# Two half groups of up kept in SBUF, and the turn of up's maxima put ahead of the second pass

## The chip, the cores and the metric

The kernel runs on one core of a Trainium2 chip, as one program with one launch. The metric is the device time of that core in microseconds, the median of the runs of one kernel. Engines are called as in the profile: PE (TensorE matmul, with PEld its weight loads), ACT (ScalarE), DVE (VectorE), POOL (GpSimd), SP (SyncE, which issues the DMAs).

## The reference

A language model's block on 2 sequences of 2048 tokens, width 256: embedding rows plus a low-rank term, a layer norm with chunked linear attention, and a layer norm with a quantised feed-forward part of inner width 768. The change lies in the feed-forward part alone:

```python
def act_qdq(x):
    qmax = 2.0 ** (ACT_BITS - 1) - 1.0          # ACT_BITS = 16
    scale = jnp.maximum(jnp.max(jnp.abs(x)) / qmax, 1e-12)
    return jnp.clip(jnp.round(x / scale), -qmax - 1.0, qmax) * scale
...
x = act_qdq(x)
up = act_qdq(x @ lpbq_dequant(w_up).T)
gate = act_qdq(x @ lpbq_dequant(w_gate).T)
sig = fixed_qdq_u16(jax.nn.sigmoid(gate))
gate = act_qdq(gate * sig)
o = act_qdq(gate * up)
return o @ lpbq_dequant(w_down).T
```

What matters: each `act_qdq` needs the largest magnitude of the whole tensor (4096 tokens by 768) before its first element can be quantised. So there are five places at which everything waits for one number: the scales of x, gate, up, silu (gate * sig) and the product.

## The kernel before, in words

The 4096 tokens are 32 tiles of 128. The feed-forward part goes by GROUPS = 8 groups of four tiles (512 tokens). A group of an inner product is MF = 6 blocks of 128 x 512, each in a PSUM bank of its own: blocks 0 to 2 lie in `scores_ps`, 3 to 5 in `side_ps`. Three blocks are a half group (SET = 3, HALF = 1536 columns), so there are HALVES = 16 halves, numbered 0 to 15; the even ones lie in `scores_ps`, the odd ones in `side_ps`. The fourth bank of each tile is free; `turn_bank`, the one of `side_ps`, is used for finding maxima. SBUF: `big` holds 16 halves in f32, `quant` 16 halves in int16, `xregion` the input x in two f16 parts. `big` is filled by gate and then silu and the product, so there is no room for up, and up is computed twice.

The order of the work:

- **Gate** (PE `gate_group`, ACT `keep`, DVE `set_max`): all 16 halves of gate go to `big`.
- **Up, first pass** (PE `up_group`, L1529): PE computes up only for its maxima. DVE's `up_half` (L1151) reads each half from PSUM, writes a maximum a row and adds SET to `up_seen`, which frees the banks for PE. In the same time ACT (`gate_half`), POOL and DVE make silu out of gate.
- **The scale of up**: after the maximum of half 15, DVE reduces all maxima (`largest_per_row`, L852) and tells PE. PE turns that column into a row (`turn_maxima`, L1240, a transpose into `turn_bank`), DVE takes the largest (L837), PE spreads it over the partitions (`spread_pick`, L1244), and DVE computes the scale (L856 to L858, `scale_ready` 3). All engines run in program order; on DVE a product of silu (L1169) and a maximum (L1148) lie between these steps.
- **Up, second pass** (PE `up_again_group`, L1542): the same products once more. ACT's `up_half` (L758) reads a half from PSUM, quantises it with the scale of up to int16 in `u16[c % 2]` (these lie in `gate_hi` and `gate_lo`, free by then) and adds SET to `up_taken`, which frees the banks. ACT's `silu_half` (L766) quantises silu once the silu scale is there (`scale_ready` 4). DVE's `product_half` (L1189) multiplies the two (L1196) and takes the maximum of the product (L1148).
- **The scale of silu** is found in the same way; its turn and spread stand in PE's program behind the third block of group 1 (`n == 1 and m == SET - 1`), that is behind half 2 of the second pass.
- **The scale of the product**, again the same, and then **down**: the product as int16, as two f16 parts, 24 matmuls a part on PE for each half, and out.

In the second pass PE's order before the change is: half 0 (starts once `up_seen` shows half 14 read), block 3 of half 1, block 4's place with the turn of up's maxima behind block 3 and the spread behind block 4, block 5, half 2, turn and spread for silu, half 3, eight spare products (`keep_warm`, L1257, whose results nobody reads), halves 4 to 15, thirty spare products, turn and spread for the product.

On ACT the order of the second pass is: `up_half` 0 and 1, a wait for `scale_ready` 4, then silu 0, silu 1, up 2, silu 2, up 3 and so on to silu 14, up 15, silu 15. `up_half(c)` waits for half c on PE and for the product c - 2 on DVE, whose int16 buffer it writes. On DVE it is product c, then the maximum of c - 1; only at the end the maximum of 14 stands ahead of product 15.

Of the kernel before, what the change touches and what calls it, by code (L numbers as in the profile page):

```python
# [30 lines left out]
P = 128  # L31
# [14 lines left out]
def lm_tower(nc, x, base, lora_a, lora_b, wq, wk, wv, wo, norm_w, w_gate, w_up, w_down, out):  # L46
# [27 lines left out]
    with ExitStack() as ctx:  # L74
# [25 lines left out]
        top = sb("top", [P, 4])  # L100
        pick = sb("pick", [P, 4])
        scales = sb("scales", [P, 32])
        idx = sb("idx", [P, TILES], I32)
        table_loader = sb("table_loader", [P, 1])
        idx_slot = sb("idx_slot", [P, GT], I32)
        stats6 = sb("stats6", [P, 2, 6])
        meanvar = sb("meanvar", [P, 2, 2, 2])
        vareps = sb("vareps", [P, 2, 2])
        rstd = sb("rstd", [P, 2, 2])
        ssq = sb("ssq", [P, H])  # L110
        denom2 = sb("denom2", [P, H])
        meansq = sb("meansq", [P, 2, H])
        onorm = sb("onorm", [P, 2, H])

        big_at = [0]

        def in_big(shape):
# [8 lines left out]
            if len(shape) == 1:  # L126
                return v
            return v.rearrange(f"p ({' '.join(names)}) -> p {' '.join(names)}",
                               **{c: k for c, k in zip(names[1:], shape[1:])})

        h_all = in_big([TILES, D])
        base_ring = in_big([GT, D])
# [168 lines left out]
        up_again_done = sem("up_again_done")  # L301
        up_taken = sem("up_taken")
        gate_done = sem("gate_done")
        gate_kept = sem("gate_kept")
# [295 lines left out]
        def _(act):  # L600
# [153 lines left out]


            act.wait_ge(scale_ready, 3)

            def up_half(q, c):  # L758

                hold_on_constant(act)  # L760
                act.wait_ge(up_again_done, q * (SLOTS * SET) + (c + 1) * SET)
                half_wait(act, prod_ready, q, c - 2)
                copy(u16[c % 2].rearrange("p (m n) -> p m n", n=GW), mlp_banks(c % 2 * SET, SET), C_UP
                     ).then_inc(up_taken, SET)
# [57 lines left out]
        def _(dve):  # L822
# [366 lines left out]
            def product_half(q, s):  # L1189
                c = s  # L1190
                if fixed(q) and SLOTS * q + c == HALVES - 1:
                    half_max(q, c - 1, prod_ready, prod_max)
                if half_due(q, c):
                    half_wait(dve, silu_quantised, q, c)
                    dve.wait_ge(up_taken, q * (SLOTS * SET) + (c + 1) * SET)
                    dve.tensor_tensor(half_of(big, q, c), half_of(quant, q, c), u16[c % 2], ALU.mult  # L1196
                                      ).then_inc(prod_ready, 1)
                if half_due(q, c - 1) and not (fixed(q) and SLOTS * q + c == HALVES - 1):
                    half_max(q, c - 1, prod_ready, prod_max)
# [34 lines left out]
        def _(pe):  # L1234
# [307 lines left out]
            def up_again_group(n):  # L1542
                for m in range(MF):
                    if fixed(n) and n == 0:
                        pe.wait_ge(up_seen, (GROUPS - 1) * MF + m + 1)
                    else:
                        pe.wait_ge(up_taken, n * MF + (m + 1 - MF))
                    project(n, m, up_hi, up_lo, up_again_done)
                    if fixed(n) and n == 0 and m == SET:
                        turn_maxima(1, turn_bank)  # L1550
                    if fixed(n) and n == 0 and m == SET + 1:
                        spread_pick(1, turn_bank)
                    if fixed(n) and n == 1 and m == SET - 1:
                        spread_largest()

            up_again_group(0)
            up_again_group(1)
            keep_warm(8, scores_ps[:, SET], up_hi[:, 0, 0:P], up_hi[:, 0, 0:GW])
            with pe.Fori(2, GROUPS) as k:
                up_again_group(k)  # L1560
            keep_warm(30, scores_ps[:, SET], up_hi[:, 0, 0:P], up_hi[:, 0, 0:GW])
            spread_largest()
# [66 lines left out]
```

## Time and profile before

| | |
|---|---|
| median of 3 runs | 610.84 us (609.76 to 615.15) |
| the profiled execution | 610.35 us, of which the span from its first to its last instruction is 608.5 us |
| PE busy | 556.5 us (91%) |
| DVE busy | 446.3 us (73%) |
| ACT busy | 330.9 us (54%) |
| POOL busy | 251.0 us (41%) |
| mean granted clock of TensorE | 0.969 of full speed |

The times of the stages by the timeline of this execution: attention to 320 us, gate from 325 to 391, the first pass of up with silu to 464, the second pass with the product to 536, down to 608. The rows below carry time from the start of the span. A clock of 1.00 is 2.4 GHz and one of 0.50 is 1.2 GHz. Busy time of PE is modelled: back to back matmuls overlap in it, so that the distance between two starts says more than the duration of one.

### The profile page before, as it was taken

What the parts mean: (1) busy time and instruction counts of PE and PEld (TensorE: products, weight loads), DVE (VectorE), ACT (ScalarE), POOL (GpSimd) and SP (SyncE); (2) the same over time, 40 slices, a digit from 0 to 9 for tenths busy, and PEclk for the clock granted to TensorE, in tenths of its full rate; (3) what the DMA queues carried; (4) which work ended last, traced back from release to release, by engine and by line L of the source; (5) the groups of instructions that cost most, each with busy time, mean ns of one, the idle gap of its engine ahead of it and who ended that gap; (6) DMA issues with size and microseconds to landing.
All of it is one profiled execution on the core that took longest, in us unless ns stands there. A gap on an engine that the chain in (4) does not pass through costs nothing.

```text
span 608.5 us, 11655 instructions
## 1 busy us (share of the span) xinstructions
PE 556.5 (91%) x3992; PEld 367.4 (60%) x3992; DVE 446.3 (73%) x850; ACT 330.9 (54%) x487; POOL 251.0 (41%) x315
## 2 busy tenths in 40 slices
PE   2578999999999999999778999998988999989997
PEld 2246877777777777787563444443333444458886
DVE  3678888888787888888873455579999898945542
ACT  0323444444444444444234665599997677769870
POOL 7145887777787777765430000035554000000000
PEclk9579999999999999999978999999999999989999
DMA  7000111110111010100000000000000000022543
GB/s 248 13 19 11 37 37 37 32 30 26 35 35 35 27 34 26 35 27 19 19 18 1 0 0 0 2 1 0 1 0 1 0 1 0 0 70 76 161 131 117
DMA packets 18956, 20.71 MB, mean 34 GB/s; under 512 B 2760, under 2 KB 17648, under 8 KB 18928
## 3 DMA queue, kind: packets, MB, share of 16 engines
q1 hardware_dynamic: 16368, 16.02, 8.2%
q0 software_dynamic: 2560, 4.33, 2.8%
q8 instruction: 16, 0.26, 0.2%
q14 instruction: 12, 0.10, 0.1%
HBM read 11.95 MB, written 8.39 MB: 33 GB/s over the span
## 4 chain that ended last, share of the span: by engine, by line
PE 65%; issue 11%; DVE 11%; POOL 8%; ACT 4%; DVEq 1%; POOLq 0%; ACTq 0%
PE side_ps L1439 9%; PE scores_ps L1504 4%; PE side_ps L1424 3%; PE scores_ps L1509 3%; PE scores_ps L1505 3%; PE side_ps L1504 3%; PE side_ps L1509 3%; PE side_ps L1505 3%; PE side_ps L1481 3%; POOL big L596 3%; PE scores_ps L1347 3%; PE side_ps L1366 2%; PE side_ps L1432 2%; PE side_ps L1592 2%; PE side_ps L1593 2%
## 5 line engine op out<-in xcount | busy, mean ns | idle before, releaser
L602 ACT ACTIVATE big<-side_ps 128x256 f16<-128x256 f32 (+5 forms) x169 | 66.4, 410 | 88.9 <-PE side_ps L1432 29.3
L602 ACT ACTIVATE quant<-big,scales 128x1536 int16<-128x1536 f32 (+3 forms) x50 | 75.4, 1511 | 13.3 <-DVE scales L858 13.3
L602 ACT ACTIVATE big<-side_ps,scales 128x256 f32<-128x256 f32 x96 | 38.8, 472 | 46.5 <-PE side_ps L1313 45.6
L567 POOL TENSOR_TENSOR onorm<-meansq,minus_half 128x8 f32<-128x8 f32 x32 | 53.0, 1658 | 24.5 <-DVE meansq L1074 24.5
L1439 PEld LDWEIGHTS side_ps<-big 128*128 128x128 f32 x512 | 61.4, 196 | 0.0
L1439 PE MATMUL side_ps<-big 128*128 128x33 f32 x512 | 61.4, 275 | 0.0
L1148 DVE TENSOR_REDUCE absmax<-big 128x1 f32<-128x1536 f32 (+1 forms) x32 | 55.7, 1745 | 0.1
L982 DVE TENSOR_SCALAR big<-big,meanvar,rstd 128x256 f32 (+1 forms) x64 | 39.6, 619 | 14.2 <-POOL rstd L573 8.0
L1347 PE MATMUL scores_ps<-big 32*128 32x128 f32 x512 | 43.9, 317 | 0.0
L1045 DVE TENSOR_TENSOR big<-scores_ps,xregion 128x512 f32<-128x512 f32 x64 | 43.3, 679 | 0.0
L589 POOL TENSOR_SCALAR gate_hi<-quant 128x512 f32<-128x512 int16 x15 | 9.3, 620 | 79.7 <-ACT quant L602 77.4
L1504 PE MATMUL scores_ps<-xregion,up_hi 128*128 (+1 forms) x96 | 36.5, 380 | 3.8 <-DVE up_absmax L1155 2.3
L1504 PE MATMUL side_ps<-xregion,up_hi 128*128 (+1 forms) x96 | 36.5, 380 | 2.8 <-DVE up_absmax L1155 2.8
L602 ACT ACTIVATE xregion<-quant 128x1536 f16<-128x1536 int16 (+3 forms) x27 | 32.8, 1214 | 7.7 <-PE side_ps L1598 3.9
L1505 PE MATMUL scores_ps<-xregion,up_lo 128*128 (+1 forms) x96 | 36.4, 379 | 0.0
L1505 PE MATMUL side_ps<-xregion,up_lo 128*128 (+1 forms) x96 | 36.4, 379 | 0.0
L527 POOL DMA_INDIRECT big<-in_L_tok_base_weight,idx_slot x32 | 33.9, 1058 | 5.9 <-issue 4.7
L652 ACT ACTIVATE big<-side_ps 128x264 f32<-128x264 f32 x32 | 12.5, 391 | 43.6 <-PE side_ps L1439 43.6
L527 POOL DMA_INDIRECT big<-in_L_tok_lora_A,idx_slot x32 | 30.2, 944 | 9.8 <-issue 9.8
L1347 PEld LDWEIGHTS scores_ps<-big 32*128 32x128 f32 x512 | 31.5, 185 | 4.6 <-issue 0.5
L1211 DVE TENSOR_TENSOR xregion<-quant,xregion 128x1536 f16<-128x1536 int16 x16 | 15.3, 958 | 25.7 <-ACT xregion L602 25.6
L552 POOL TENSOR_TENSOR rstd<-vareps,minus_half 128x1 f32<-128x1 f32 x32 | 18.1, 566 | 38.0 <-DVE vareps L976 37.4
(181 smaller groups left out, 1462.5 us busy)
## 6 DMA issues: line engine op xcount, KB each, us to landing
h_kept<-big SPq DMA_DIRECT2D x32, 128.0 KB
xregion<-h_kept SPq DMA_DIRECT2D x8, 512.0 KB, 3.9
out_h<-xregion SPq DMA_DIRECT2D x16, 256.0 KB, 2.4
xregion<-in_L_ffn_w_up SPq DMA_DIRECT2D x1, 768.0 KB
xregion<-in_L_ffn_w_gate SPq DMA_DIRECT2D x1, 768.0 KB
xregion<-in_L_ffn_w_down SPq DMA_DIRECT2D x1, 768.0 KB
big<-in_L_tok_base_weight,idx_slot POOLq DMA_INDIRECT x32, 2.9
big<-in_L_tok_lora_A,idx_slot POOLq DMA_INDIRECT x32, 2.4
```

Of the source, the lines that this page charges most:

```text
L527: pool.indirect_dma_start(dst[:, n], None, table, bass.IndirectOffsetOnAxis(ap=idx_slot[:, n:n + 1], axis=0)).then_inc(gathered[n], 16)
L567: pool.tensor_tensor(onorm[:, c % 2], meansq[:, c % 2], minus_half[:], ALU.pow).then_inc(onorm_ready, 1)
L596: pool.tensor_tensor(big[:, share], big[:, share], share_gate, ALU.mult).then_inc(share_ready, 1)
L602: return act.activation(dst, src, ACT.Copy, scale=scale)
L982: dve.tensor_scalar(dst[:, c % 2:c % 2 + 1], h_all[:, at(g * GT + c, 1), :], meanvar[:, c % 2, which, 0:1], rstd[:, c % 2, which:which + 1 ...
L1045: dve.tensor_tensor(probs[:, (u - 1) % 2, r].rearrange("p r n t -> p r (n t)"), scores_ps[:, r, 0:NG * P], causal.rearrange("p (r n) -> p ...
L1148: dve.tensor_reduce(absmax[:, at(q * SLOTS + c, 1)], half_of(big, q, c), AX.X, ALU.max, apply_absolute_value=True).then_inc(done, 1)
L1347: last = pe.matmul(scores_ps[:, r, n * P:(n + 1) * P], qkt_ring[rows, (u - 1) % GT, NG + n], qkt_ring[rows, (u - 1) % GT, n], start=True, ...
L1439: last = pe.matmul(lo_bank[:, h * DV:(h + 1) * DV], probs[:, c % 2, h % HG, h // HG], v_ring[:, c % GT, h], start=False, stop=(h == H - 1) ...
L1504: pe.matmul(bank, hi[:, k, cols], xh[:, k, xs], start=(k == 0), stop=False)
L1505: pe.matmul(bank, lo[:, k, cols], xh[:, k, xs], start=False, stop=False)
L1509: last = pe.matmul(bank, hi[:, k, cols], xl[:, k, xs], start=False, stop=(k == KD - 1))
```

## The change

The last two halves of up (14 and 15) are no longer computed twice. Once DVE has read their maxima, ACT copies each from PSUM to a new SBUF tile `up_kept` in f32 and signals `up_set_kept`; later ACT's `up_half` quantises them from there. PE's second pass ends after half 13. PE's first half of the second pass now waits for the first of these copies, and half 1 for the second one. Turn and spread of up's maxima stand ahead of the whole second pass, behind eight spare products. The spare products at the end of the second pass become 45 instead of 30. On DVE the maximum of the product's half 14 goes behind product 15. To make room, five small tiles of the attention stage (stats6, ssq, denom2, meansq, onorm; 60 f32 columns) move to the head of `big`, so that everything of the attention stage in `big` begins 240 bytes later.

```diff
+        up_kept = sb("up_kept", [P, 2, HALF])
-        stats6 = sb("stats6", [P, 2, 6])
-        ssq = sb("ssq", [P, H])
-        denom2 = sb("denom2", [P, H])
-        meansq = sb("meansq", [P, 2, H])
-        onorm = sb("onorm", [P, 2, H])
...
+        stats6 = in_big([2, 6])
+        ssq = in_big([H])
+        denom2 = in_big([H])
+        meansq = in_big([2, H])
+        onorm = in_big([2, H])
         h_all = in_big([TILES, D])
...
             run_halves(act, gate_half)
 
+            for p in range(2):
+
+                act.wait_ge(up_seen, (HALVES - 1 + p) * SET)
+                copy(up_kept[:, p].rearrange("p (m n) -> p m n", n=GW), mlp_banks(p * SET, SET)
+                     ).then_inc(up_set_kept, 1)
+
             act.wait_ge(scale_ready, 3)
 
             def up_half(q, c):
 
+                if fixed(q) and SLOTS * q + c >= HALVES - 2:
+
+                    act.wait_ge(up_set_kept, SLOTS * q + c - (HALVES - 3))
+                    half_wait(act, prod_ready, q, c - 2)
+                    copy(u16[c % 2], up_kept[:, c % 2], C_UP).then_inc(up_taken, SET)
+                    return
...
             def product_half(q, s):
                 c = s
-                if fixed(q) and SLOTS * q + c == HALVES - 1:
-                    half_max(q, c - 1, prod_ready, prod_max)
...
-                if half_due(q, c - 1) and not (fixed(q) and SLOTS * q + c == HALVES - 1):
+                if half_due(q, c - 1):
                     half_max(q, c - 1, prod_ready, prod_max)
...
                     if fixed(n) and n == 0:
-                        pe.wait_ge(up_seen, (GROUPS - 1) * MF + m + 1)
+                        pe.wait_ge(up_set_kept, m // SET + 1)
                     else:
                         pe.wait_ge(up_taken, n * MF + (m + 1 - MF))
                     project(n, m, up_hi, up_lo, up_again_done)
-                    if fixed(n) and n == 0 and m == SET:
-                        turn_maxima(1, turn_bank)
-                    if fixed(n) and n == 0 and m == SET + 1:
-                        spread_pick(1, turn_bank)
                     if fixed(n) and n == 1 and m == SET - 1:
                         spread_largest()
 
+            keep_warm(8, scores_ps[:, SET], up_hi[:, 0, 0:P], up_hi[:, 0, 0:GW])
+            spread_largest()
             up_again_group(0)
             up_again_group(1)
             keep_warm(8, scores_ps[:, SET], up_hi[:, 0, 0:P], up_hi[:, 0, 0:GW])
-            with pe.Fori(2, GROUPS) as k:
+            with pe.Fori(2, GROUPS - 1) as k:
                 up_again_group(k)
-            keep_warm(30, scores_ps[:, SET], up_hi[:, 0, 0:P], up_hi[:, 0, 0:GW])
+            keep_warm(45, scores_ps[:, SET], up_hi[:, 0, 0:P], up_hi[:, 0, 0:GW])
             spread_largest()
```

## Rows read from the trace of the kernel before

**Rows 1.** Busy by stage: stretch, length, PE, PEld, DVE, ACT, POOL, clock, DMA

```profile
0.00:320.00 320.00, 284.49 (x2482) 220.90 (x2483) 249.71 (x657) 122.98 (x333) 213.38 (x270) 0.95 0.13 38
...
489.00:528.00 39.00, 39.00 (x183) 17.65 (x181) 35.10 (x22) 30.04 (x20) 0.00 (x0) 1.00 0.00 0
...
541.00:608.00 67.00, 62.85 (x575) 55.76 (x572) 28.44 (x48) 45.34 (x32) 0.00 (x0) 1.00 0.35 110
```

**Rows 2.** Timeline of DVE between the passes: start, duration, line, what

```profile
464.77 0.17 DVE L852 TENSOR_REDUCE maxima<-up_absmax 128x1 f32<-128x16 f32 x1
...
466.10 0.28 DVE L837 TENSOR_REDUCE top<-side_ps 1x1 f32<-1x128 f32 x1
```

**Rows 3.** Timeline of PE, first pass's end to half 4

```profile
459.03 0.59 PE L1509 MATMUL side_ps<-xregion,up_hi 128*128 x2
...
460.02 0.39 PE L1504 MATMUL scores_ps<-xregion,up_hi 128*128 128x512 f16 x1 [0.40 <-DVE up_absmax L1155]
...
467.28 0.38 PE L1244 MATMUL side_ps<-top,ones 1*128 1x1 f32 x2
...
467.59 0.39 PE L1504 MATMUL side_ps<-xregion,up_hi 128*128 128x512 f16 x1
...
470.29 0.39 PE L1504 MATMUL scores_ps<-xregion,up_hi 128*128 128x512 f16 x1 [1.22 <-ACT gate_hi L602]
...
474.35 0.27 PE L1240 MATMUL side_ps<-ident,maxima 128*1 128x128 f32 x1
...
479.20 1.89 PE L1257 MATMUL scores_ps<-up_hi 128*128 128x512 f16 x8
...
481.33 0.39 PE L1504 MATMUL scores_ps<-xregion,up_hi 128*128 x1 [0.24 <-ACT gate_hi L602]
```

**Rows 4.** Timeline of ACT: a copy of gate, then between the passes

```profile
386.83 1.45 ACT L602 ACTIVATE big<-scores_ps 128x1536 f32<-128x1536 f32 x1 [2.71 <-PE scores_ps L1509]
...
462.92 1.48 ACT L602 ACTIVATE big<-big 128x1536 int32<-128x1536 f32 x1
...
468.69 1.54 ACT L602 ACTIVATE gate_hi<-scores_ps,scales 128x1536 int16<-128x1536 f32 x1 [4.29 <-DVE scales L858]
...
476.11 3.04 ACT L602 ACTIVATE quant<-big,scales 128x1536 int16<-128x1536 f32 x2 [4.44 <-DVE scales L858]
```

**Rows 5.** Groups by line, 489 to 528: count, busy, mean, idle before

```profile
L602 ACT ACTIVATE gate_lo<-side_ps,scales 128x1536 int16<-128x1536 f32 x5 | 7.7, 1541 | 4.4 <-issue 2.6 <-PE side_ps L1509 1.8
```

**Rows 6.** Timeline of DVE at the second pass's end

```profile
523.56 1.76 DVE L1196 TENSOR_TENSOR big<-quant,gate_lo 128x1536 f32<-128x1536 int16 x1 [0.55 <-ACT quant L602]
...
525.23 1.75 DVE L1148 TENSOR_REDUCE absmax<-big 128x1 f32<-128x1536 f32 x1
...
532.44 1.75 DVE L1196 TENSOR_TENSOR big<-quant,gate_lo 128x1536 f32<-128x1536 int16 x1
...
536.08 0.17 DVE L852 TENSOR_REDUCE maxima<-absmax 128x1 f32<-128x16 f32 x1
```

**Rows 7.** Timeline of PE, half 15 to down

```profile
527.95 6.64 PE L1257 MATMUL scores_ps<-up_hi 128*128 128x512 f16 x30
...
536.30 0.27 PE L1240 MATMUL side_ps<-ident,maxima 128*1 128x128 f32 x1 [1.71 <-DVE maxima L852]
...
540.62 0.27 PE L1579 MATMUL scores_ps<-down_hi,xregion 128*128 128x256 f16 x1
...
545.16 0.28 PE L1592 MATMUL scores_ps<-down_hi,xregion 128*128 128x256 f16 x1 [0.43 <-ACT xregion L602]
```

**Rows 8.** Busy time and clock of short stretches, columns as in rows 1

```profile
469.00:470.30 1.30, 0.08 (x2) 0.02 (x2) 1.28 (x1) 1.30 (x2) 0.00 (x0) 1.00 0.00 0
...
534.60:537.00 2.40, 0.33 (x2) 0.14 (x2) 1.89 (x3) 0.00 (x0) 0.00 (x0) 1.00 0.00 0
...
537.00:540.30 3.30, 3.30 (x9) 1.41 (x10) 0.81 (x4) 2.04 (x4) 0.00 (x0) 0.51 0.89 290
...
322.00:325.40 3.40, 3.19 (x9) 1.29 (x10) 2.54 (x7) 1.84 (x3) 0.00 (x0) 0.50 0.00 0
```

More of the change, by code:

```diff
@@ L302, in lm_tower @@
         up_taken = sem("up_taken")
+        up_set_kept = sem("up_set_kept")
         gate_done = sem("gate_done")
```

## The prediction

> **What bounds the kernel now.** I read the views in this order: busy time by stage, the timeline of each engine around the two passes of up, the groups by line of the second pass, and last the clock of short stretches. By stage [rows 1], PE is busy 284.5 of 320 us in attention, all 39.0 us of 489 to 528, where up is computed again, and 62.9 of 67 us in down. In the second pass the next engine is not far: DVE is busy 35.1 of the same 39 us. ACT there waits 4.4 us ahead of its five reads of `side_ps`, for PE [rows 5]. One half costs PE (527.95 - 481.33) / 12 = 3.885 us, from the start of half 4 to the first spare product behind half 15 [rows 3, 7]. It costs DVE a product and a maximum: 525.23 - 523.56 = 1.67 us from one to the next [rows 6], so 3.33 us for two. PE leads by 0.55 us a half, no more.
>
> The places that matter are the three scales. The one of silu is the tightest: PE starts half 2 at 470.29, when ACT has freed the banks, and comes to the turn of silu's maxima at 474.35 [rows 3]. That turn follows the last matmul of half 2 at once, with no wait for DVE in its row. ACT starts on silu at 476.11 [rows 4], 1.76 us behind the turn, and PE starts half 4 at 481.33, which is 5.22 us behind ACT's start: two silus, a product, `up_half` 2 lie between.
>
> **The change, part by part.**
>
> *Two halves fewer on PE.* PE's second pass has 14 halves instead of 16: 2 x 3.885 = 7.77 us less. This is the largest number in the change, and the question is who can use it.
>
> *The two copies on ACT.* A copy of the same shape, f32 from PSUM to f32 in SBUF, takes 1.45 us [rows 4]. ACT ends its last piece of silu at 462.92 + 1.48 = 464.40 and then idles 4.29 us for the scale of up, until 468.69 [rows 4]. Halves 14 and 15 have both been read by 464.77, when DVE reduces all maxima [rows 2]. So the copies run 464.4 to 465.85 and to 467.3, inside that idle time: no cost on ACT. Without that cover they would cost 2.9 us. Later ACT quantises halves 14 and 15 from SBUF instead of PSUM. A copy of silu of the same size and types from SBUF takes (3.04 us for two, started back to back) about as long as the 1.54 us from PSUM [rows 4]: nothing.
>
> *What PE now waits for.* Before, PE began the second pass at 460.02 [rows 3], as soon as DVE had read half 14, and had half 0 and most of half 1 computed when the scale of up came. After, behind the first pass (last row at 459.03 plus 0.43) come eight spare products, 1.89 us by the same eight at 479.20 [rows 3], and then the turn. It needs DVE's maxima at 464.77 + 0.17 = 464.94 [rows 2]. DVE looks for the largest only behind its piece of silu, at 466.1 to 466.38 [rows 2], so the spread is at 466.43, and the next matmul 467.59 - 467.28 = 0.31 us behind it [rows 3]: half 0 starts at 466.74. The first copy is done by then. Half 0 thus starts 6.7 us later than before, and PE stands nearly idle from 461.3 to 466.7. The scale of up itself comes at the same time, since DVE's order is unchanged.
>
> *What is queued behind it.* PE has half 0, 1 and 2 in front of silu's turn. Before, two of them were done while others worked; after, all three lie between the spread and the turn: 3 x 3.885 = 11.66 us, plus 0.17 us for the last result (474.35 - 470.29 is 4.06 against 3.885). At full clock the turn is at 466.74 + 11.66 + 0.17 = 478.57, against 474.35: 4.22 us late. ACT's `up_half` 0 and 1 follow halves 0 and 1 and end well ahead of that, and half 2's banks are free before PE has done half 1, so they add nothing. Behind the turn wait DVE (the largest, the scale), ACT (silu 0), then `up_half` 2, then PE's half 4: all of it shifts by the same amount.
>
> *The clock.* At 534.6 to 537.0 PE does 0.33 us of work in 2.4 us, and the following 3.3 us of steady work are granted 0.51; around 322 us the same, 3.4 us at 0.50. A gap of 1.3 us at 469 left it at 1.00 [rows 8]. The new idle stretch is 5.4 us with two short operations in it, longer than the one that lost the clock. I take a loss: about 3.3 us at half speed, in which 1.65 us of full-speed work is done and 1.65 us is lost. Bounds: none lost; or, if the low clock lasts for twice that row's work behind the idle stretch, 3.3 us. I take 1.65, the value of the nearest rows.
>
> The Trainium skill ("TensorE: Matmul & The Clock Gate", Part 1, on the HAM clock gate) says that the low clock is the default and only activity lifts it, so that an idle PE falls back. By that rule the loss is certain and this sum stands; by the row at 469 alone it would be zero and the sum 1.65 us smaller.
>
> *The stretch between.* From half 4 to half 13 PE sets the pace as before, shifted by 4.22 + 1.65 = 5.87 us. Half 13 would end, before, at 527.95 - 7.77 = 520.18.
>
> *The end of the pass.* Product 13 starts on DVE at 523.56 before [rows 6], and its silu and its up come through the shifted chain: 529.4 after. From there DVE has seven pieces: product 13, maximum 12, product 14, maximum 13, product 15, maxima 14 and 15. Before, they took until the row at 536.08, which is 12.52 us, with waits for halves that PE still computed. After, halves 14 and 15 wait for nothing on PE; ACT needs (1.5 + 1.5) x 2 = 6 us for up 14, silu 14, up 15, silu 15, and product 15 is due on DVE 6.67 us behind product 13. So DVE runs without a gap: 6 x 1.67 + 1.75 + 0.04 = 11.8 us. The new order of maximum 14 and product 15 saves the small wait of a maximum for its own product. Gain: 0.7 us. Of PE's 7.77 us nothing else arrives: behind half 13 DVE alone sets the time.
>
> *45 spare products.* Thirty took 6.64 us, so 45 take 9.96. PE ends half 13 at about 526.1 and the spare ones at 536.0; the turn is at 536.30 - 0.7 + 5.9 = 541.5. They end 5.5 us ahead of it (before: 1.7 us ahead), so they delay nothing and protect nothing either: the clock was lost here before [rows 8] and is lost again. The first matmul of down came 540.62 - 536.30 = 4.32 us behind the turn, and PE waited 0.43 us for ACT at 545.16 [rows 7]. A low clock that lasts into down would cost up to 1.65 us less this 0.43; one that ends sooner gains nothing, for ACT sets the pace there. I take 0.1, bounds 0 and 1.2.
>
> *The moved small tiles.* No instruction is added. Addresses in `big` shift by 240 bytes. No row shows what a start address costs. Bounds: zero, and 1% of the 320 us of attention, 3.2 us, if it did touch the matmuls that read `big`. DMAs are at 0.13 of their time there [rows 1] and run ahead. Taken: zero.
>
> *Sum.* +4.22 + 1.65 - 0.7 + 0.1 = +5.25 us. The profiled execution took 610.35 us, span 608.5 and 1.85 around it; after: 615.6. It lies 0.5 below the median of the runs, which gives 610.84 + 5.25 = 616.1 us. I say 616.0. (One per cent is 6.1 us, about what a measurement of this kernel can tell from no change.)
>
> **The rivals.**
>
> *A, the likeliest, 0.54:* as summed, 615 to 617 us.
>
> *B, the clock holds between the passes, 0.14:* 610.84 + 3.6 = 614.4. For it: eight spare products, and a short gap kept the clock at 469. Against it: the idle stretch is four times that gap.
>
> *C, the low clock lasts longer, in the second pass or into down, 0.13:* half 0 and 1 run slow up to 3.3 us of loss, or down starts slow: 617 to 619. For it: PE comes to both places from a longer idle stretch than any in the old rows. Against: both old losses lasted 3.3 to 3.4 us under load.
>
> *D, the other side: PE's saving arrives whole, 0.08:* the end of the pass goes by PE, and two halves fewer give 7.77 us against the 5.87 of the late turn: 610.84 - 1.9 = 608.9. It decides if DVE could take product and maximum much faster than 1.67 us each once PE and ACT are off PSUM. Against it: 1.67 is the distance in [rows 6], and with it the seven pieces cannot take less than 11.8 us.
>
> *E, the moved tiles slow attention, 0.05:* up to 3.2 us on top: 619.2. For: PE is busy nearly throughout there. Against: nothing but start addresses changes.
>
> *F, that the change doesn't do what it says:* the second pass would keep 16 halves. The loop's bound and ACT's early return make 14 certain; no chance of its own. The rest, 0.06, is spread on both sides.
>
> **How the numbers follow.** The predicted time is A's. The range, 613.0 to 618.8, holds A, B and nearly all of C; outside lie D, E's far end and half of the rest. Chances: over 616.95 us is slower by more than 1%: C and E with the upper part of A, 0.31. Under 604.7 would need D and more: 0.03. Within 1%: 0.66.
>
> **What would show each step.** In the profile after: copies `up_kept` on ACT at 464.4 and 465.9; PE's half 0 at 466.7 and not at 460; clock near 0.5 for some 3 us from about there; silu's turn at 480.2 (478.6 in B); ACT's first silu at 482; half 4 at 487.2; PE busy without a gap to 526; DVE's seven last pieces without a gap to 541.3; the turn of the product at 541.5; down as long as before, 67 us. The prediction is wrong if silu's turn comes ahead of 478, if DVE's pieces come closer than 1.67 us, or if attention's 320 us move.

## The result, and the profile after

The kernel after takes 619.57 us (median of 20 runs, 614.57 to 622.74). The kernel before, timed beside it, takes 613.54 us (median of 20 runs, 608.89 to 616.0). The ratio is 1.0098, with a 95% interval from 1.0069 to 1.0126: the change makes the kernel slower by 1.0%, 6.0 us (4.2 to 7.7 by the interval). The forecast was 0.85%, 5.25 us, in the same direction; but the time lies above the range, which ended at 618.8.

The profiled execution of the kernel after took 619.84 us, with a span of 618.0. That is 9.5 us more than the execution of before, so two single executions overstate the change by more than half. To see where the time lies, cut the span at three rows that every version has:

- **A**, from the start to DVE's reduction of up's maxima,
- **B**, from there to ACT's first copy of silu behind the silu scale,
- **C**, from there to DVE's reduction of the product's maxima,
- **D**, from there to the end of the span.

The four ends in the timeline of the kernel after, from DVE and ACT (start, duration, engine, line, what):

```profile
468.50 0.17 DVE L866 TENSOR_REDUCE maxima<-up_absmax 128x1 f32<-128x16 f32 x1
```

```profile
469.36 1.44 ACT L604 ACTIVATE up_kept<-side_ps 128x1536 f32<-128x1536 f32 x1
...
476.17 1.54 ACT L604 ACTIVATE gate_hi<-scores_ps,scales 128x1536 int16<-128x1536 f32 x1 [5.37 <-PE scores_ps L1521]
...
485.42 3.04 ACT L604 ACTIVATE quant<-big,scales 128x1536 int16<-128x1536 f32 x2 [3.82 <-DVE scales L872]
```

```profile
532.87 1.76 DVE L1208 TENSOR_TENSOR big<-quant,gate_lo 128x1536 f32<-128x1536 int16 x1 [0.55 <-ACT quant L604]
...
539.53 1.75 DVE L1208 TENSOR_TENSOR big<-quant,gate_lo 128x1536 f32<-128x1536 int16 x1
...
544.64 0.17 DVE L866 TENSOR_REDUCE maxima<-absmax 128x1 f32<-128x16 f32 x1
```

So A is 468.50, against 464.77 [rows 2]; B is 485.42 - 468.50 = 16.92, against 476.11 - 464.77 = 11.34 [rows 2, 4]; C is 544.64 - 485.42 = 59.22, against 536.08 - 476.11 = 59.97 [rows 4, 6]; D is 618.0 - 544.64 = 73.36, against 72.42. The parts that the change touches add 5.58 - 0.75 + 0.94 = 5.77 us, close to the 6.0 of the timed runs. The other 3.73 us of the two profiles lie in A. Besides the moved tiles A holds only the eight spare products (463.19) and the start of ACT's first copy (468.03), and DVE's row of maxima waits for neither; e1 below shows that the difference arises ahead of 60 us.

PE in the kernel after, between the passes:

```profile
463.19 1.89 PE L1269 MATMUL scores_ps<-up_hi 128*128 128x512 f16 x8
...
468.72 0.27 PE L1252 MATMUL side_ps<-ident,maxima 128*1 128x128 f32 x1 [3.64 <-DVE maxima L866]
...
470.05 0.58 PE L1256 MATMUL side_ps<-top,ones 1*128 1x1 f32 x2 [1.05 <-DVE top L851]
...
470.56 0.61 PE L1516 MATMUL scores_ps<-xregion,up_hi 128*128 128x512 f16 x1
...
475.89 0.38 PE L1516 MATMUL side_ps<-xregion,up_hi 128*128 128x512 f16 x1
...
479.77 0.38 PE L1516 MATMUL scores_ps<-xregion,up_hi 128*128 128x512 f16 x1
...
483.66 0.27 PE L1252 MATMUL side_ps<-ident,maxima 128*1 128x128 f32 x1
...
490.64 0.39 PE L1516 MATMUL scores_ps<-xregion,up_hi 128*128 x1 [0.24 <-ACT gate_hi L604]
```

These answer to [rows 3]. The eight spare products run at once, then PE waits 3.64 us for DVE's maxima and 1.05 us for the largest. Half 0 starts at 470.56 and half 1 at 475.89, 5.33 us later, where half 1 and half 2 take 3.88 each (479.77 - 475.89). The clock of those stretches, and of the start of down (stretch, its length, PE, PEld, DVE, ACT, POOL busy, clock, DMA share, GB/s):

```profile
464.90:468.50 3.60, 0.18 (x1) 0.00 (x0) 3.53 (x5) 3.51 (x4) 2.50 (x3) 1.00 0.00 0
470.60:473.30 2.70, 2.70 (x8) 1.00 (x8) 2.53 (x7) 0.20 (x1) 1.25 (x1) 0.50 0.00 0
473.30:476.00 2.70, 2.70 (x14) 1.17 (x12) 2.70 (x3) 0.00 (x0) 0.00 (x0) 0.96 0.00 0
545.30:549.20 3.90, 3.59 (x10) 1.65 (x11) 1.06 (x5) 2.21 (x4) 0.00 (x0) 0.50 0.81 263
549.20:553.30 4.10, 4.10 (x26) 2.98 (x25) 0.96 (x1) 4.04 (x5) 0.00 (x0) 0.66 0.02 5
```

0.50 is TensorE's level of 1.2 GHz and 1.00 that of 2.4 GHz. Silu's turn on PE is at 483.66. DVE, which looks for the largest behind it, had been waiting since the end of its own work:

```profile
477.75 0.17 DVE L866 TENSOR_REDUCE maxima<-absmax 128x1 f32<-128x16 f32 x1
...
483.97 0.28 DVE L851 TENSOR_REDUCE top<-side_ps 1x1 f32<-1x128 f32 x1 [6.05 <-PE side_ps L1252]
```

The same row in the kernel before:

```profile
474.66 0.28 DVE L837 TENSOR_REDUCE top<-side_ps 1x1 f32<-1x128 f32 x1 [0.36 <-PE side_ps L1240]
```

DVE has silu's maxima at 477.9 and stands idle for 6.05 us, where it waited 0.36 us before. That is the late turn which the forecast named.

### The profile page after: what moved, and what is told of

The parts are those of the page before. It is cut to its first block, busy times and chain, and to the rows that moved or that the text cites. A ratio compares the mean times of both kernels' runs of the same rounds, so it can differ in the third digit from the quotient of the medians.

```text
span 618.0 us, 11623 instructions
## 1 busy us (share of the span) xinstructions
PE 557.9 (90%) x3979; PEld 368.9 (60%) x3979; DVE 446.3 (72%) x850; ACT 333.4 (54%) x489; POOL 250.6 (41%) x315
## 4 chain that ended last, share of the span: by engine, by line
PE 66%; issue 12%; DVE 10%; POOL 8%; ACT 3%; DVEq 1%; POOLq 0%; ACTq 0%
PE side_ps L1451 9%; PE scores_ps L1516 4%; PE side_ps L1436 3%; PE scores_ps L1521 3%; PE scores_ps L1517 3%; PE side_ps L1521 3%; PE side_ps L1516 3%; PE side_ps L1517 3%; PE side_ps L1493 3%; POOL big L598 3%; PE scores_ps L1359 3%; PE side_ps L1378 2%; PE side_ps L1444 2%; PE side_ps L1321 2%; PE side_ps L1322 2%
## 5 line engine op out<-in xcount | busy, mean ns | idle before, releaser
L569 POOL TENSOR_TENSOR big<-big,minus_half 128x8 f32<-128x8 f32 x32 | 53.0, 1656 | 26.0 <-DVE big L1088 26.0
L1451 PE MATMUL side_ps<-big 128*128 128x33 f32 x512 | 62.8, 279 | 0.0
L1451 PEld LDWEIGHTS side_ps<-big 128*128 128x128 f32 x512 | 62.7, 200 | 0.0
L1516 PE MATMUL scores_ps<-xregion,up_hi 128*128 (+1 forms) x90 | 34.8, 387 | 2.2 <-DVE up_absmax L1169 1.9
L1516 PE MATMUL side_ps<-xregion,up_hi 128*128 (+1 forms) x90 | 34.2, 380 | 2.4 <-DVE up_absmax L1169 2.4
L1517 PE MATMUL scores_ps<-xregion,up_lo 128*128 (+1 forms) x90 | 34.6, 385 | 0.0
L1517 PE MATMUL side_ps<-xregion,up_lo 128*128 (+1 forms) x90 | 34.1, 379 | 0.0
```

The costliest lines, as they stand in the source:

```text
L569: pool.tensor_tensor(onorm[:, c % 2], meansq[:, c % 2], minus_half[:], ALU.pow).then_inc(onorm_ready, 1)
L1451: last = pe.matmul(lo_bank[:, h * DV:(h + 1) * DV], probs[:, c % 2, h % HG, h // HG], v_ring[:, c % GT, h], start=False, stop=(h == H - 1) ...
L1516: pe.matmul(bank, hi[:, k, cols], xh[:, k, xs], start=(k == 0), stop=False)
L1517: pe.matmul(bank, lo[:, k, cols], xh[:, k, xs], start=False, stop=False)
```

## The experiments

All distances in one table; the time ratio is to the kernel before, with its 95% interval. "Half 4" is the distance from the end of A to the start of PE's half 4.

| kernel | A | half 4 | B | C | D | B+C+D | ratio |
|---|---|---|---|---|---|---|---|
| before | 464.77 | 16.56 | 11.34 | 59.97 | 72.42 | 143.73 | |
| after | 468.50 | 22.14 | 16.92 | 59.22 | 73.36 | 149.50 | 1.0098 (1.0069 to 1.0126) |
| e1, tiles moved only | 469.80 | 16.57 | 11.35 | 59.97 | 72.28 | 143.60 | 1.0008 (0.9977 to 1.0039) |
| e2, turn first only | 468.75 | 22.18 | 16.96 | 59.97 | 72.22 | 149.15 | 1.0095 (1.0056 to 1.0133) |
| e3, after, turn put back | 468.48 | 24.40 | 19.18 | 59.22 | 72.92 | 151.32 | 1.0110 (1.0062 to 1.0157) |
| e4, after, 24 spare products | 466.46 | 20.50 | 15.29 | 59.21 | 72.54 | 147.04 | 1.0103 (1.0058 to 1.0149) |
| e5, after, silu's turn earlier | 464.26 | 22.01 | 13.30 | 62.70 | 72.54 | 148.54 | 1.0100 (1.0051 to 1.0149) |
| e6, e4 and e5 together | 469.58 | 20.10 | 11.40 | 62.69 | 72.53 | 146.62 | 1.0031 (1.0003 to 1.0059) |
| e10, e6 without spare products at half 4 | 463.88 | 18.37 | 11.39 | 60.97 | 72.56 | 144.92 | 1.0016 (0.9981 to 1.0050) |
| e7, early copy | 463.52 | 17.81 | 12.60 | 59.22 | 72.26 | 144.08 | 1.0006 (0.9977 to 1.0035) |
| e8, e7 and silu first | 469.47 | 18.83 | 13.61 | 58.57 | 72.25 | 144.43 | 1.0001 (0.9973 to 1.0030) |
| e9, e8 and 13 spare products | 466.65 | 16.45 | 11.23 | 58.58 | 72.24 | 142.05 | 0.9963 (0.9925 to 1.0001) |
| e12, e9 without 3 spare products | 470.65 | 16.44 | 11.22 | 58.58 | 72.25 | 142.05 | 0.9952 (0.9922 to 0.9982) |
| e11, after, 68 spare products | 469.48 | 22.83 | 17.61 | 59.23 | 72.28 | 149.12 | 1.0109 (1.0055 to 1.0163) |

A runs from 463.52 to 470.65 with no relation to the version, so the distances behind it tell more of an edit than the ratio does. Each row is one execution.

If "half 4" is taken from B + C, one number is left for each way of ending the pass: 54.75 us with 16 halves (before, e1, e2), 54.0 with 14 (after, e3 to e7, e10, e11) and 53.35 with 14 and silu first (e8, e9, e12), to within 0.02. All that an edit between the passes does to B + C is thus what it does to the start of half 4.

### e1: the moved tiles alone

```diff
-        stats6 = sb("stats6", [P, 2, 6])
+        stats6 = in_big([2, 6])
... (ssq, denom2, meansq, onorm likewise)
```

> The kernel before with the five small tiles at the head of big and nothing else of the change. Distances used in all runs: A, from the start to the reduction of up's maxima (464.77 before, 468.50 after); B, from there to the first silu copy of ACT (11.34 before, 16.92 after); C, from there to the reduction of the product's maxima (59.97 before, 59.22 after); D, from there to the end (72.4 before, 73.4 after). Theory 1 (the time lies in PE's order and in the clock): ratio to before 1.000 within its interval, B 11.3, C 60.0. Rival E (the shifted start addresses slow attention): A longer in the steady part of attention, ratio 1.003 to 1.006. Rival G (the new layout changes how often the clock falls in the first 60 us): same steady part, but A longer by 1 to 4 us in most executions.

Ratio 1.0008 within 0.9977 to 1.0039; B, C and D as before. A was 5.0 us longer than in the profile of before, and the steady part shows that this is not the layout. From the first norm statistics behind 55 us to the end of A it is 464.77 - 56.29 = 408.48 us in the kernel before, 468.50 - 59.99 = 408.51 after, 469.80 - 61.14 = 408.66 here:

```profile
56.29 0.42 DVE L967 BATCH_NORM_STATS2 stats<-big 128x6 f32<-128x256 f32 x1
```

```profile
59.99 0.42 DVE L981 BATCH_NORM_STATS2 big<-big 128x6 f32<-128x256 f32 x1
```

```profile
61.14 0.41 DVE L967 BATCH_NORM_STATS2 big<-big 128x6 f32<-128x256 f32 x1
```

Between these three, A varies by 5.03 us, and all but 0.2 of it lies ahead of these rows. Over all fourteen executions the row comes at 56.29 to 63.59 us and the rest of A takes 406.9 to 408.7 us, with the kernel before at 408.48 and e2, whose tiles are not moved either, at 408.08. The clock at 50 to 60 us, in the same three executions:

```profile
50.00:60.00 10.00, 9.35 (x84) 7.12 (x84) 7.95 (x27) 3.84 (x11) 6.98 (x9) 1.00 0.07 15
```

```profile
50.00:60.00 10.00, 9.52 (x62) 6.70 (x61) 5.65 (x20) 3.11 (x9) 5.91 (x7) 0.66 0.06 15
```

```profile
50.00:60.00 10.00, 9.52 (x62) 7.24 (x62) 4.71 (x19) 2.74 (x8) 5.61 (x6) 0.61 0.03 9
```

The start of the kernel is a sequence of short matmuls and waits, and in which of its stretches the low clock falls differs from one execution to the next. The stretch from the norm statistics ahead of these rows, at 48 to 50 us, up to them takes 8.3 us in the six executions with a clock of 1.00 at 50 to 60 us (before, e4, e5, e7, e9, e10) and 10.8 to 13.3 us in the eight with 0.50 to 0.66. Rival E, up to 3.2 us more in attention, falls. Rival G is not fully excluded by one profile, but 12 timed runs put the layout's whole effect within 0.4%.

### e2: the turn first, all halves still computed twice

```diff
-                    if fixed(n) and n == 0 and m == SET:
-                        turn_maxima(1, turn_bank)
-                    if fixed(n) and n == 0 and m == SET + 1:
-                        spread_pick(1, turn_bank)
...
+            keep_warm(8, scores_ps[:, SET], up_hi[:, 0, 0:P], up_hi[:, 0, 0:GW])
+            spread_largest()
             up_again_group(0)
```

> The kernel before with one part of the change: eight spare products, then turn and spread of up's maxima ahead of the second pass; all 16 halves are still computed twice, and half 0 still waits only for DVE's maxima. Theory 1: half 0 starts 0.3 us behind the spread, silu's turn comes three halves later: B 16.9 with the clock lost, 15.5 without; C 60.0, as in the kernel before; ratio 1.009. Rival H (the late turn is due to the wait for the copies into SBUF): B 11.3 to 12, ratio 1.000.

B 16.96, C 59.97. The moved turn alone makes the whole loss in B, to 0.04 us, and C is that of the kernel before, since the halves 14 and 15 are not kept. The wait for the copies is not needed for the loss, and rival H falls.

### e3: the copies, and the turn in its old place

```diff
-            keep_warm(8, scores_ps[:, SET], up_hi[:, 0, 0:P], up_hi[:, 0, 0:GW])
-            spread_largest()
             up_again_group(0)
...
+                    if fixed(n) and n == 0 and m == SET:
+                        turn_maxima(1, turn_bank)
+                    if fixed(n) and n == 0 and m == SET + 1:
+                        spread_pick(1, turn_bank)
```

> The kernel after with turn and spread of up's maxima back in their old place, behind blocks 3 and 4 of the second pass, and without the eight spare products: the copies into SBUF and the 14 halves stay. Theory 1 says that either part alone is enough: half 0 waits for the first copy, 1.1 us behind the reduction of up's maxima; the scale of up comes 5 us later still, since it waits behind four blocks, and ACT reads half 0 only then; silu's turn behind half 2 waits for the banks of half 0: B 18 to 20, C 59.2, ratio 1.012 to 1.016. Rival H2 (only the moved turn costs): B 12, C 59.2, ratio 0.999.

PE's first row of the second pass here:

```profile
469.50 0.61 PE L1516 MATMUL scores_ps<-xregion,up_hi 128*128 128x512 f16 x1 [6.17 <-ACT up_kept L604]
```

It waits 6.17 us for ACT's copy, and up's turn, behind four blocks, comes 8.86 us behind the reduction instead of 0.22. B is 19.18. So with half 0 waiting for the copy, the order of the kernel after (turn ahead, behind eight spare products) is better by 2.3 us. Some 1.2 us of that is the clock: half 0 takes 476.04 - 469.50 = 6.54 us here, against 5.33. With half 0 late, either order loses. How much the turn's place alone is worth e3 does not tell, since it changes the spare products too.

### e4: 24 spare products ahead of the turn

```diff
-            keep_warm(8, scores_ps[:, SET], up_hi[:, 0, 0:P], up_hi[:, 0, 0:GW])
+            keep_warm(24, scores_ps[:, SET], up_hi[:, 0, 0:P], up_hi[:, 0, 0:GW])
             spread_largest()
```

> The kernel after with 24 spare products instead of 8 ahead of the turn of up's maxima, so that PE works nearly until the turn. Theory 1: the granted clock stays at 1.00 there, half 0 takes 3.9 us instead of 5.3, B 15.5, C 59.2; ratio to before 1.007 instead of 1.010. Rival I (the clock costs nothing there, for another wait is as long): B 16.9.

B 15.29: 1.63 us less, where 1.4 were expected. PE waits 0.19 us for the maxima, and the clock is 1.00 from 466.8 on. Rival I falls, and the clock's part of the loss is shown: with it B is 5.58 longer than before, without it 3.95. The size of that part varies: in the four executions with eight spare products ahead of the turn, half 0 takes 5.33 (after), 5.58 (e2), 5.60 (e5) and 6.03 us (e11), against 3.88 at full clock. The ratio does not resolve this with four runs of the version (it reads 1.0103); the distances carry it.

### e5, e6 and e10: how long the queue is

e5 asks whether the place of silu's turn is the cause:

```diff
-                    if fixed(n) and n == 1 and m == SET - 1:
+                    if fixed(n) and n == 0 and m == MF - 1:
                         spread_largest()
```

> The kernel after with silu's turn and spread one half earlier in PE's program, behind half 1 instead of half 2. Distances: A from the start to the reduction of up's maxima, B from there to ACT's first silu copy (11.34 before, 16.92 after), C from there to the reduction of the product's maxima (59.97 before, 59.22 after), D from there to the end. Theory 1: the turn waits for PE's halves 0 and 1 only, one half of 3.9 us less: B 13.0, C 59.2; ratio to before 1.003. Rival J (the queue ahead of the turn is not what counts; silu's scale is late for the clock or for DVE): B stays above 16.

e6 has this line and the 24 spare products of e4.

> The kernel after with both: 24 spare products ahead of the turn of up's maxima and silu's turn behind half 1. Theory 1: B 11.5, as in the kernel before, C 59.2, so 0.6 us less than before in this stretch; ratio 0.999. If the two causes overlapped, B would be 13.

B behaved as expected, 13.30 and 11.40. C did not: it grew from 59.2 to 62.7, and both sums B + C hardly moved (76.00 after 76.14, and 74.09 after 74.50). The scale of silu came in time and nothing was won. PE's rows in e6 say why:

```profile
471.44 0.39 PE L1516 MATMUL scores_ps<-xregion,up_hi 128*128 128x512 f16 x1
...
479.22 0.27 PE L1252 MATMUL side_ps<-ident,maxima 128*1 128x128 f32 x1
...
480.17 0.39 PE L1516 MATMUL scores_ps<-xregion,up_hi 128*128 128x512 f16 x1
...
487.95 1.89 PE L1269 MATMUL scores_ps<-up_hi 128*128 128x512 f16 x8
...
489.68 0.38 PE L1516 MATMUL scores_ps<-xregion,up_hi 128*128 x1
```

Silu's turn is at 479.22, 9.64 us behind the reduction, as before. But halves 2 and 3 now stand behind it, from 480.17 to 487.95, then the eight spare products, and half 4 follows in an unbroken row at 489.68. No wait for ACT is left in front of half 4; before there was one [rows 3]. PE's own chain, half 0 to 13, started at 471.44 and never stopped, and that alone puts half 4 at 20.1 us behind the reduction, where it was 16.56.

> 24 spare products ahead of up's turn, silu's turn behind half 1, and the eight spare products between half 3 and half 4 left out. With them, silu's scale was in time (B 11.4) but C had grown from 59.2 to 62.7. Theory 2, formed after that: PE's chain of 14 halves without a break sets the end of the second pass from half 0 on, and the queue ahead of silu's turn was only the first place to show it; the eight spare products lie in that chain. Then C falls by their 1.7 to 1.9 us, to 60.9, B stays 11.4. Theory 1 (only silu's turn was late, and C grew for some other reason, such as a bank wait on ACT): C stays 62.7.

```diff
             up_again_group(1)
-            keep_warm(8, scores_ps[:, SET], up_hi[:, 0, 0:P], up_hi[:, 0, 0:GW])
```

C fell to 60.97, by 1.72 us, B stayed at 11.39. That is theory 2: once the second pass starts late, PE's chain is the bound from half 0 on. The queue ahead of silu's turn, to which the prediction gave the whole delay, was one of two chains of nearly the same length: with the clock kept, half 4 starts 20.50 us behind the reduction by way of silu's scale (e4) and 20.10 by PE's products alone (e6).

### e7, e8 and e9: half 14 copied early

If the late start of half 0 is the root, the remedy is to free its banks earlier. ACT's last sigmoid and the piece behind it have slack, since DVE takes them last. So ACT copies half 14 ahead of its last sigmoid, and the turns stand where they neither wait nor delay:

```diff
                     copy(half_of(big_steps, q, c), half_of(big, q, c), SIG_STEPS).then_inc(steps_ready, 1)
+                    if fixed(q) and SLOTS * q + c == HALVES - 2:
+                        keep_up(0)
...
-            keep_warm(8, scores_ps[:, SET], up_hi[:, 0, 0:P], up_hi[:, 0, 0:GW])
-            spread_largest()
             up_again_group(0)
...
-                    if fixed(n) and n == 1 and m == SET - 1:
+                    if fixed(n) and n == 0 and m == 1:
+                        turn_maxima(1, turn_bank)
+                    if fixed(n) and n == 0 and m == 2:
+                        spread_pick(1, turn_bank)
+                    if fixed(n) and n == 1 and m == 1:
                         spread_largest()
```

> A version that keeps the two halves and PE busy: ACT copies half 14 as soon as DVE has read it, ahead of its last sigmoid, so that PE's half 0 starts 2 us ahead of the reduction of up's maxima; up's turn and spread stand behind blocks 1 and 2 of half 0, silu's behind block 1 of half 2; 3 spare products instead of 8 ahead of half 4, 60 at the end of the pass. Theory 1: clock 1.00 throughout the stretch, B 11.3, C 59.2, D as before (72.4): ratio 0.999. Rival K (the copy ahead of ACT's last sigmoid delays silu): B 12.8, ratio 1.001.

B was 12.60 and not 11.3, the number of rival K. e8 adds another order of ACT's last quarter:

```diff
+                if fixed(q) and q == HALVES // SLOTS - 1:
+                    if s == 0:
+                        silu_half(q, 0)
+                    if s < SLOTS - 1:
+                        silu_half(q, s + 1)
+                        up_half(q, s + 1)
+                    return
```

> As the version before, and in ACT's last quarter silu c + 1 stands ahead of up's half c + 1 (silu 12, silu 13, up 13, silu 14, up 14, silu 15, up 15). Theory 1: product 13 then waits for PE's half 13 and one copy of 1.5 us instead of two; DVE's seven last pieces start 1.0 us earlier: B 11.3, C 58.2; ratio 0.997. Rival L (DVE is not free earlier, since it has fallen behind itself): C 59.2.

C fell to 58.57, by 0.65 us instead of the 1.0 expected: product 13 now follows the maximum ahead of it without a wait, so DVE itself is the bound from there on and ACT's order has no more to give at this place:

```profile
528.23 1.75 DVE L1172 TENSOR_REDUCE absmax<-big 128x1 f32<-128x1536 f32 x1
529.89 1.75 DVE L1218 TENSOR_TENSOR big<-quant,gate_lo 128x1536 f32<-128x1536 int16 x1
```

B was 13.61. The cause of the long B was not ACT's copy, though, as e9 shows. In e7 PE stood idle between its passes, and the clock fell (the stretches 458.4 to 461.5 and 461.5 to 465.7 of e7):

```profile
458.40:461.50 3.10, 0.00 (x0) 0.00 (x0) 3.10 (x4) 3.10 (x4) 1.48 (x2) 1.00 0.00 0
461.50:465.70 4.20, 4.20 (x12) 1.60 (x13) 3.26 (x6) 4.11 (x3) 1.72 (x4) 0.59 0.00 0
```

The blocks ahead of up's turn then ran slowly, and the turn came 2.27 us behind the reduction (3.07 in e8). Hence e9, e8 with one line more:

```diff
+            keep_warm(13, scores_ps[:, SET], up_hi[:, 0, 0:P], up_hi[:, 0, 0:GW])
             up_again_group(0)
```

> The early copy with silu first, and 13 spare products between the first pass and half 0. In the two versions before, PE idled 3.1 us there and half 0 ran at the low clock in part, so that up's turn came 2.3 and 3.1 us behind the reduction of up's maxima. B is the distance from that reduction to ACT's first silu copy, C from there to the reduction of the product's maxima, D from there to the end. Theory 1: the clock stays at 1.00, the turn comes within 1.0 us, B 11.3, C 58.6, so B + C 69.9 against 71.3 before; D 72.3; ratio 0.998. Rival K (the copy ahead of ACT's last sigmoid delays silu, whatever PE's clock does): B 12.6 again.

The same two stretches in e9, and PE's rows:

```profile
461.40:464.60 3.20, 2.91 (x14) 1.12 (x12) 3.20 (x4) 3.20 (x4) 1.46 (x2) 1.00 0.00 0
464.60:468.60 4.00, 3.98 (x19) 1.76 (x19) 3.93 (x8) 3.91 (x3) 1.62 (x3) 1.00 0.00 0
```

```profile
461.34 2.97 PE L1279 MATMUL scores_ps<-up_hi 128*128 128x512 f16 x13
...
464.62 0.39 PE L1526 MATMUL scores_ps<-xregion,up_hi 128*128 128x512 f16 x1 [0.31 <-ACT up_kept L604]
...
467.22 0.27 PE L1262 MATMUL side_ps<-ident,maxima 128*1 128x128 f32 x1
...
476.12 0.27 PE L1262 MATMUL side_ps<-ident,maxima 128*1 128x128 f32 x1 [0.45 <-DVE maxima L876]
...
483.10 0.39 PE L1526 MATMUL scores_ps<-xregion,up_hi 128*128 x1
```

The turn comes 0.57 us behind the reduction, B is 11.23, and ACT's copy is as early as in e7. Rival K falls. B + C is 69.81, against 71.31 before; with D, 1.68 us less than the kernel before. The ratio is 0.9963 (0.9925 to 1.0001).

```diff
             up_again_group(1)
-            keep_warm(3, scores_ps[:, SET], up_hi[:, 0, 0:P], up_hi[:, 0, 0:GW])
```

> The version with the early copy, 13 spare products ahead of half 0 and silu first (B 11.23, C 58.58, D 72.24), without its 3 spare products ahead of half 4. There half 4 starts 0.14 us behind ACT's half 2, so it waits for ACT's banks and not for PE's chain. Theory 2 (PE's chain counts from half 0 only where it is not broken by a wait for ACT): B, C and D stay within 0.1 us, ratio to before 0.997. Rival: C falls by 0.6 us, as the eight products did by 1.7 in the version whose chain had no break. It is also a second timing of nearly the same kernel: both together say whether it is faster than before.

B, C and D stayed as they were, so three spare products in front of a wait for ACT cost nothing, where eight in an unbroken chain cost 1.7 us (e10). The ratio of this version is 0.9952 (0.9922 to 0.9982): 610.57 us against 613.87. It is faster than the kernel before by 0.5%, and its interval lies below that of the kernel after (from 1.0069), which was timed against before in another set.

### e11: spare products up to the turn of the product

```diff
-            keep_warm(45, scores_ps[:, SET], up_hi[:, 0, 0:P], up_hi[:, 0, 0:GW])
+            keep_warm(68, scores_ps[:, SET], up_hi[:, 0, 0:P], up_hi[:, 0, 0:GW])
```

> The kernel after with 68 spare products instead of 45 at the end of the second pass, so that PE works until the turn of the product's maxima. Theory: the clock is 1.00 when down starts; B 16.9 or, by the clock at its first place, 15.3 to 17; C 59.2; D 72.3 instead of 73.4. Rival M (down's start is set by ACT alone, the low clock there costs nothing): D 73.4 as in the kernel after.

D is 72.28, 1.08 us less than after. PE's row of the eight spare products ahead of down, in the kernel after and here:

```profile
546.12 3.60 PE L1269 MATMUL scores_ps<-up_hi 128*128 128x512 f16 x8
```

```profile
547.49 1.90 PE L1269 MATMUL scores_ps<-up_hi 128*128 128x512 f16 x8
...
549.83 0.27 PE L1589 MATMUL scores_ps<-down_hi,xregion 128*128 128x256 f16 x1 [0.43 <-ACT xregion L604]
```

3.60 us at the low clock against 1.90, and here PE waits 0.43 us for ACT at its first matmul of down, so ACT sets D's start; no execution has a D below 72.22. D is not 73.4 as rival M has it. But 1.08 us is not the worth of the 23 spare products, because the profiled execution of the kernel after was itself a slow one at this place. The low clock at this place differs between executions: five more versions have the same 45 spare products and the same wait of 5.5 us at this turn. Their D is 72.53 to 72.56 (e4, e5, e6, e10) and 72.92 (e3). In all six the eight spare products ahead of down run slowly, 3.44 to 3.60 us; what differs is how long the low clock lasts into down, with a mean clock from 0.66 (after) to 0.99 (e5) in the same 4.1 us. The median of the six is 72.55, so 68 spare products are worth 0.3 us as a rule, from one execution of theirs. Nor does the low clock always cost: e1 lost it too (3.39 us for the eight), and its D is 72.28.

B came out at 17.61, above the 17 of the expectation, since the low clock lasted longer between the passes in this execution (half 0 took 6.03 us). That is chance, as nothing ahead of it was changed, and it hides the gain in D in the total (ratio 1.0109 with four runs of the version).

## Why the prediction was right and where it was wrong

The steps, as it put them, by distances from the reduction of up's maxima where a position is meant:

| step | forecast | measured |
|---|---|---|
| ACT's copies inside its idle time | no cost | 468.03 and 469.36, ahead of the scale at 472.2: none |
| start of half 0 | 1.97 us behind the reduction | 2.06 |
| clock lost in the second pass | 1.65 us | 1.45 (by e4: 1.63; in e2, e5 and e11 1.70, 1.72 and 2.15) |
| delay of silu's scale | 5.87 us | 5.58 |
| gain at the end of the pass | 0.7 us | 0.75 |
| start of down | 0.1, bounds 0 to 1.2 | 0.94 (0.11 to 0.50 in the five other executions with 45 spare products) |
| moved tiles | zero | zero (e1) |
| sum | +5.25 us | +5.77 by the profiles, +6.0 by the timed runs |

**The mechanism was right.** PE gives up 7.77 us of work and the pass does not end sooner, because it starts late, and at its end DVE alone sets the time. DVE's last seven pieces took 544.64 - 532.87 = 11.77 us without a gap, as forecast (11.8).

**The step that failed is the base of the sum.** "610.84 + 5.25 = 616.1" took the median of three runs for the kernel's time. Those three are the first of the 20 runs, and over all 20 that kernel has 613.54, from 608.89 to 616.0; the four later sets of 17 to 29 runs have medians of 613.14 to 613.9. Of the 3.6 us between 616.0 and 619.57, 2.7 are this base and 0.8 the change itself, and the interval of the measured change, 4.2 to 7.7 us, holds the 5.25 that were forecast. On the base of 613.54 the same sum gives 618.8. The range was built from the unknown costs of the change alone; it had no term for a kernel whose own runs spread over 7 us. Three runs between 609.76 and 615.15 had shown that spread, and the profiled execution, at 610.35, was from its lower end: its clock was at 1.00 from 50 to 60 us, where e1's was at 0.61.

**The start of down** is the term that is furthest off in the profile, 0.94 instead of 0.1, but it is not shown to be mis-sized. The sum took the nearest old case, where the low clock was back at full level when down began. In this execution of the kernel after it was still low when down's matmuls ran, 0.66 on average from 549.2 to 553.3, and PE is the bound of that stage. Four of the five other executions with the same end read 0.11 to 0.14, as forecast, and e3 reads 0.50. "They delay nothing and protect nothing" was right of the 45 spare products: the clock was lost behind them in all six.

**A row that was read too strongly.** "ACT there waits 4.4 us ahead of its five reads of `side_ps`, for PE": the row [rows 5] puts 1.8 us of that down to PE and 2.6 to no releaser that the profile shows. The sum does not use it, and that PE sets the pace from half 4 on is borne out by the 54.0 us above.

**A reason that was only half of the matter: the place of silu's turn.** The prediction laid the whole delay on the three halves queued ahead of it. e5 and e6 took one half out of that queue: B fell by 3.6 to 3.9 us and C rose by 3.5. The number came out right with half of the reason missing, which is luck in part: both chains, through silu's scale and through PE's products, had grown to nearly the same length, so that either alone gives nearly the same delay. Rival D's condition, that DVE needs much less than 1.67 us a piece, did not come about: the last seven pieces kept that distance.

**The clock:** the fall between the passes, the likeliest case, is what happened, and rival B (the clock holds) did not in any version with eight spare products or none ahead of the idle time.

## What to carry to other kernels

Work taken from an engine pays only if the engine may start the rest at the same time: here two halves of 16 were saved, but the first could not begin before its banks were copied, and its start moved from 4.75 us ahead of the reduction to 2.06 behind it, by 6.8 us. When a queue looks like the cause of a delay, work out also when the engine's whole chain would be done without that queue; e6 removed the queue and won 0.4 us. And before a range is written, the spread of the kernel's own runs belongs into it: here the median of three runs that spread over 5.4 us lay 2.7 us below that of twenty. The same goes for single profiles: the 0.94 us at the start of down was mostly gone in four of five other executions with the same instructions there.

## What the runs showed of the hardware that was not expected

- The same program differs by up to 7 us between executions: 608.89 to 616.0 for the kernel before. Over the fourteen profiles, one for each version, a fixed row of attention's statistics comes at 56.29 to 63.59 us, and from there to the reduction of up's maxima it is 406.9 to 408.7 us. The slow starts are those with the low clock at 50 to 60 us.
- Idle time of PE alone does not tell whether the clock falls. Ahead of the product's turn the kernel before, e1 and e2 have the same thirty spare products and the same wait of 1.71 us. The eight products behind the turn took 3.40 us in the kernel before [rows 7, 8] and 3.39 in e1, at the low clock, but 1.90 in e2, where the clock stayed at 1.00:

```profile
545.91 0.27 PE L1240 MATMUL side_ps<-ident,maxima 128*1 128x128 f32 x1 [1.71 <-DVE maxima L852]
...
546.86 1.90 PE L1257 MATMUL scores_ps<-up_hi 128*128 128x512 f16 x8
```

- ACT quantises 1536 columns of f32 to int16 from SBUF in 1.56 us (`up_kept`, in the kernel after) and from PSUM in 1.54: where up lies makes a difference of 0.02 us.

```profile
529.83 1.54 ACT L604 ACTIVATE gate_lo<-side_ps,scales 128x1536 int16<-128x1536 f32 x1 [0.97 <-PE side_ps L1521]
...
532.74 1.56 ACT L604 ACTIVATE gate_hi<-up_kept,scales 128x1536 int16<-128x1536 f32 x1
```
